# Zeroing, load order and batch 1's routing moved in the opening of a fused LoRA/MoE kernel, with TensorE multiplying zeros there

### What does this kernel compute?

```python
xn = layernorm(x)                               # x: 2 x 1024 x 512, fp32
# s: a quantised (NF4, blocks of 64) block with LoRA
attn = (lin(xn, 0) + lin(xn, 1) + lin(xn, 2)) / 3     # lin = x @ dequant(codes).T + LoRA
x1 = xn + lin(attn, 3)
h = silu(x1 @ Wg) * (x1 @ Wu)                   # 512 -> 1792, both with LoRA
s = x1 + h @ Wd                                 # with LoRA
# g: 3 experts (tanh, gelu, silu), 2 per batch, chosen by the batch's first token
ratio = mean|xn[:, 307:]| / (mean|xn[:, :307]| + 1e-8)
scores = softmax([xn, ratio] @ gate_w + gate_b); top_val, top_idx = top_k(scores, 2)
moe = sum_i top_val[..., i] * (act_j(xn @ w1[j] + b1[j]) @ w2[j] + b2[j]),  j = top_idx[:, 0, i]
out = x + s * silu(moe)
```

### What does the change do?

`lora` and `stack` are zeroed on VectorE instead of GpSimd, as its last memsets at the start. `busy(n)` issues n matmuls of 128x128 by 512 on the zeroed `stack` into bank 7 and is called with 20 ahead of the first transpose and with 12 ahead of the expert passes. The two halves of the weight staging buffer are swapped, and W2's first load is issued after four transposes instead of eight. In the opening, statistics, scales and normalisation are interleaved in another way, and the scaled identities move behind. In the first pass `w_low(0, 1)` comes one tile earlier, statistics of batch 1 are spread, logits and factors come later, and each router product is issued behind its own tile. In the second pass batch 1's transposes and routers are spread over both halves. The decode steps are dealt anew, and each LoRA product is issued one slot ahead of its use. Only the file's core is shown.

```diff
         reg_b = sb("reg_b", [P, NST * D], F32)
         xs_first = reg_b[:, 0:HALF * D].rearrange("p (s d) -> p s d", d=D)
         wpair = reg_b[:, 4096:8192].bitcast(F16).rearrange("p (w h k f) -> p w h k f", w=2, h=2, k=KT)
-        wstage = reg_b[:, 0:4096].rearrange("p (w n) -> p w n", w=2)
+        wstages = reg_b[:, 0:4096].rearrange("p (w n) -> p w n", w=2)
+        wstage = [wstages[:, 1, :], wstages[:, 0, :]]
         x1T = reg_b[:, :].bitcast(F16).rearrange("p (h k t) -> p h k t", h=2, k=KT)
 
 
...
             VEC_FIRST += [(q, 1)] + after[0:1] + [(q, 2)] + after[1:2] + [(q, 3), (q, 4)] + after[2:3] + [(q, 5)]
             SCA_FIRST += [(q, e) for e in range(NTERM)] + ([(q - 1, HIGH)] if q > ATTN else [])
         MOE_TILES = 16 * 2 * B
-        SLOT_STEPS = [0, 0, 0, 4, 0, 0, 0, 0, 0, 0, 0, 2, 1, 2, 3, 2,
-                      0, 0, 1, 0, 0, 1, 3, 2, 2, 3, 4, 1, 0, 3, 3, 3,
-                      3, 0, 0, 0, 2, 3, 3, 3, 4, 4, 2, 2, 4, 4, 3, 4,
-                      2, 0, 0, 3, 2, 3, 2, 3, 4, 3, 3, 3, 3, 3, 3, 2,
-                      5, 4, 5, 4, 1,
-                      3, 3, 3, 2, 3, 3, 3, 3, 3, 2, 3, 3, 3, 3, 3, 2]
+        SLOT_STEPS = [0, 0, 0, 0, 0, 0, 0, 0, 0, 1, 1, 0, 1, 2, 2, 2,
+                      1, 1, 0, 0, 1, 3, 3, 3, 3, 3, 1, 2, 2, 3, 2, 3,
+                      1, 0, 0, 2, 3, 3, 3, 3, 0, 2, 4, 1, 4, 4, 4, 4,
+                      1, 2, 0, 2, 3, 3, 3, 3, 3, 3, 3, 3, 3, 3, 3, 3,
+                      5, 5, 4, 4, 1,
+                      3, 3, 3, 3, 3, 3, 3, 3, 3, 3, 3, 3, 3, 3, 3, 0]
         VEC_FIRST = dealt(VEC_FIRST, SLOT_STEPS)
         SCA_FIRST = followed(SCA_FIRST, VEC_FIRST)
 
...
         LORA_AT = {}
         lora_slot = {q: j for j, steps in enumerate(VEC_FIRST) for q, n in steps if n == LORA and has_lora(q)}
         for q, j in lora_slot.items():
-            before = lora_slot.get(q - 2 if q >= ATTN + 2 else None if q >= ATTN else q - 1 if q % 4 == 0 else q - 3, -3)
-            LORA_AT.setdefault(max(j - 2, min(before + 2, j - 1)), []).append(q)
+            LORA_AT.setdefault(j - 1, []).append(q)
 
 
 
...
             load_x(6)
             j = expert(0)
             load_b1(j, 0)
+            sp.wait_ge(xt_ps, 4)
+            load_w(j, 0, 1)
             sp.wait_ge(setup_done, 2)
             for p in range(4):
                 load_codes(p)
             sp.dma_start(ascl[:, :, :], attn_scales).then_inc(attn_in, 16)
+            load_scales_o(0)
             sp.wait_ge(xt_ps, HALF)
-            load_w(j, 0, 1)
-            load_scales_o(0)
             j = expert(1)
             load_w(j, 1, 0)
             load_b1(j, 1)
...
         def _(gp):
 
             gp.sem_inc(mix_free, 1)
-            nc.gpsimd.memset(lora[:, 0:5, :], 0.0).then_inc(lora_zero, 1)
-            nc.gpsimd.memset(stack[:, :], 0.0).then_inc(stack_zero, 1)
             gp.wait_ge(factors_hi, 2)
             gp.wait_ge(factors_lo, 2)
             for h in range(2):
...
 
             nc.scalar.activation(warm[:, :], epst[:, :], ACT.Sqrt)
             stds(0, 2)
+            absolute_raw(0)
+            absolute_raw(1)
             stds(2, 4)
-            absolute_raw(0)
             token_high(0)
-            absolute_raw(1)
+            absolute_raw(2)
             stds(4, 6)
-            absolute_raw(2)
             absolute_raw(3)
+            absolute_raw(4)
             stds(6, 8)
-            for t in range(4, HALF):
+            for t in range(5, HALF):
                 absolute_raw(t)
             for t in range(1, 4):
                 token_high(t)
...
                                                  bias=b1t[:, slot, f:f + 1], scale=1.0 / WS).then_inc(act_ready, 1)
                             if n == 0 and t in (1, 2):
                                 token_high(5 + t)
-                            if n == 0 and t in (3, 4):
-                                factor_high(t - 3)
-                            if n == 1 and t:
-                                token_high(HALF + t)
-                            if t == (5 if n == 0 else 1):
+                            if n == 0 and t in (4, 5):
+                                factor_high(t - 4)
+                            if n == 1 and t % 2:
+                                token_high(HALF + (t + 1) // 2)
+                            if t == (3 if n == 0 else 1):
                                 act.wait_ge(w_in[1], 16 * n + 16)
                                 w_high(1)
                             first_steps(g)
                 if n == 0:
                     exps(0)
                     stds(HALF, NST)
+                if n == 2:
+                    exps(1)
                 for s in range(8):
                     g = 16 * n + 8 + s
                     if s == 2 and n + 1 < 2 * B:
...
                         absolute(HALF + s, act32[:, s % ACT_BUFS, :])
                         if s == 4:
                             token_high(HALF)
-                    if n == 1 and s == 5:
-                        exps(1)
+                    if n == 1 and s in (1, 3, 5):
+                        token_high(HALF + 4 + (s + 1) // 2)
                     if slot == 0:
                         if s == 0:
                             act.wait_ge(mix_free, b + 1)
...
             vector.memset(epst[:, :], EPS)
             vector.memset(ones[:, :], 1.0)
             vector.memset(idx[:, :], 0).then_inc(setup_done, 2)
+            vector.memset(lora[:, 0:5, :], 0.0).then_inc(lora_zero, 1)
+            vector.memset(stack[:, :], 0.0).then_inc(stack_zero, 1)
             vec.sem_inc(usum, 3)
             vec.sem_inc(down_read, 4)
             for w in range(2):
...
                                             WS, wpair[:, 0, 0, k, :], ALU.mult,
                                             ALU.subtract).then_inc(first_w_ready if k + 1 < KT else w_ready[0], 1)
 
-            def pair(g):
-                stats(2 * g)
-                stats(2 * g + 1)
-                aggregate(2 * g, 2 * g + 2)
-
             def scales(g):
                 reciprocals(g, 2 * g, 2 * g + 2)
                 shifts(g, 2 * g, 2 * g + 2)
 
-            pair(0)
-            vec.wait_ge(eye_in, 16)
-            vector.tensor_scalar(ident3[:, :], ident[:, :], 3.0, None, ALU.mult)
-            vector.tensor_scalar(ident64[:, :], ident[:, :], WS, None, ALU.mult).then_inc(ident_ready, 1)
+            stats(0)
+            stats(1)
+            aggregate(0, 2)
+            stats(2)
             scales(0)
-            pair(1)
+            stats(3)
+            aggregate(2, 4)
+            normalise(0)
+            stats(4)
             scales(1)
-            normalise(0)
-            pair(2)
+            stats(5)
+            aggregate(4, 6)
             normalise(1)
+            stats(6)
             scales(2)
+            stats(7)
+            aggregate(6, 8)
             vec.wait_ge(router_in, 16 * 4)
             vector.tensor_scalar(gw6[:, :, 0:E], gw[:, :, :], WS, None, ALU.mult).then_inc(gw_ready, 1)
             vec.wait_ge(gw_ready, 1)
             vector.scalar_tensor_tensor(gw6[:, :, E:2 * E], gw[:, :, :], WS, gw6[:, :, 0:E], ALU.mult,
                                         ALU.subtract).then_inc(gw_ready, 1)
             token_low(0)
-            pair(3)
+            scales(3)
             normalise(2)
-            scales(3)
-            normalise(3)
             first_logits(0)
-            normalise(4)
-            normalise(5)
+            for t in range(3, 7):
+                normalise(t)
             abs_sums(0)
-            normalise(6)
+            vec.wait_ge(eye_in, 16)
+            vector.tensor_scalar(ident64[:, :], ident[:, :], WS, None, ALU.mult).then_inc(ident_ready, 1)
             choose(0)
             for t in range(1, 4):
                 token_low(t)
-            normalise(7)
             vec.wait_ge(idx_ready, 1)
             j = vec.value_load(idx[0:1, 0:1], min_val=0, max_val=E - 1)
             for k in range(KT):
                 first_w_low(j, k)
+            normalise(7)
             choose_second(0)
             token_low(4)
             token_low(5)
...
                                          ALU.subtract).then_inc(hmix_ready, 1)
                     if n == 0 and t in (1, 2):
                         token_low(5 + t)
-                    if n == 0 and t == 4:
-                        logits(0)
-                    if n == 0 and 2 <= t < 6:
-                        stats(HALF + 2 * t - 4)
-                        stats(HALF + 2 * t - 3)
+                    if n == 0 and t == 1:
+                        vector.tensor_scalar(ident3[:, :], ident[:, :], 3.0, None, ALU.mult).then_inc(ident_ready, 1)
+                    if t == (4 if n == 0 else 2):
+                        w_low(n, 1)
+                    if n == 0 and t in (1, 2, 3):
+                        stats(HALF + 2 * t - 2)
+                        stats(HALF + 2 * t - 1)
+                    if n == 0 and t in (4, 5):
+                        stats(HALF + 2 + t)
```

(58 more changed lines are left out.)

### Where does the old version spend its time?

How to read it: one execution, slowest core, us unless ns; L and a number is a source line. 1 busy time by engine, 2 the same in 40 slices (tenths; PEclk the granted TensorE clock), 3 DMA queues, 4 the chain that set the end, 5 groups by cost and what they waited for, 6 DMA issues and landing times.

```text
span 737.6 us, 10822 instructions
## 1 busy us (share of the span) xinstructions
PE 698.9 (95%) x3478; PEld 327.9 (44%) x3478; DVE 543.3 (74%) x947; ACT 399.1 (54%) x656; POOL 20.9 (3%) x29
## 2 busy tenths in 40 slices
PE   1797988999999999999999999999999999999996
PEld 0443444444444444455454444444444444444443
DVE  6667567898799895777777676766857677897644
ACT  3666856589876675576476363644535451521111
POOL 4005000000000000000000000000000000000000
PEclk9998999999999999999999999999999999999999
DMA  7646003424116221122122211111011244401111
GB/s 281 223 127 151 16 11 133 153 80 126 44 58 199 72 72 57 36 66 69 59 56 58 58 57 57 28 57 58 29 58 56 83 145 158 186 0 57 57 44 71
DMA packets 31605, 62.81 MB, mean 85 GB/s; under 512 B 4896, under 2 KB 5120, under 8 KB 31136
## 3 DMA queue, kind: packets, MB, share of 16 engines
q1 hardware_dynamic: 29744, 56.44, 23.7%
q0 software_dynamic: 1824, 5.91, 2.6%
HBM read 53.24 MB, written 9.09 MB: 85 GB/s over the span
## 4 chain that ended last, share of the span: by engine, by line
PE 79%; DVE 11%; ACT 5%; issue 3%; DMA 1%; DVEq 0%; SPq 0%; ACTq 0%
PE ps L1241 25%; PE ps L1242 25%; PE ps L1243 25%; DVE suma L931 4%; ACT term L586 2%; PE ps L1253 1%; PE ps L1433 1%; DVE bst L801 1%; ACT reg_d L674 1%; DVE reg_d L1070 1%; DMA reg_b<-in_w 1%; PE ps L1295 1%; DVE reg_b L970 1%; DVE reg_a L828 1%; DVE suma L933 1%
## 5 line engine op out<-in xcount | busy, mean ns | idle before, releaser
L586 ACT ACTIVATE term<-codes,tbias 128x512 f32<-128x512 int32 x290 | 190.2, 714 | 7.1 <-DVE suma L931 6.9
L1241 PE MATMUL ps<-reg_b,reg_c 128*128 (+1 forms) x448 | 170.0, 379 | 0.0
L1243 PE MATMUL ps<-reg_b,reg_c 128*128 (+1 forms) x448 | 169.9, 379 | 0.0
L1242 PE MATMUL ps<-reg_b,reg_c 128*128 (+1 forms) x448 | 169.9, 379 | 0.0
L931 DVE SCALAR_TENSOR_TENSOR suma<-term,suma 128x512 f32<-128x512 f32 x174 | 119.5, 687 | 20.2 <-ACT term L586 16.2
L1142 DVE SCALAR_TENSOR_TENSOR reg_d<-ps,reg_d 128x512 f32<-128x512 f32 x56 | 38.6, 690 | 91.2 <-PE ps L1243 79.2
L733 ACT ACTIVATE reg_d<-reg_d 128x512 f16<-128x512 f32 x56 | 35.4, 631 | 112.8 <-DVE reg_d L1142 112.8
L1241 PE MATMUL ps<-reg_c,reg_d 128*128 128x512 f16 x224 | 85.0, 379 | 0.0
L1243 PE MATMUL ps<-reg_c,reg_d 128*128 128x512 f16 x224 | 85.0, 379 | 0.0
L1242 PE MATMUL ps<-reg_c,reg_d 128*128 128x512 f16 x224 | 85.0, 379 | 0.0
L729 ACT ACTIVATE reg_d<-ps 128x512 f32<-128x512 f32 x56 | 33.3, 594 | 76.4 <-PE ps L1243 76.4
(11 more groups left out here) (186 smaller groups left out, 890.2 us busy)
## 6 DMA issues: line engine op xcount, KB each, us to landing
codes<-in_unit_codes SPq DMA_DIRECT2D x42, 256.0 KB, 2.7
scl<-in_unit_scales SPq DMA_DIRECT2D x84, 128.0 KB, 3.0
reg_b<-in_w SPq DMA_DIRECT2D x7, 1024.0 KB, 6.7
codes<-in_attn_codes SPq DMA_DIRECT2D x16, 256.0 KB, 2.6
m_store<-reg_c POOLq DMA_DIRECT2D x2, 2048.0 KB, 8.5
reg_c<-in_w SPq DMA_DIRECT2D x4, 768.0 KB, 10.6
reg_c<-in_x SPq DMA_DIRECT2D x2, 1024.0 KB, 14.3
reg_b<-in_x SPq DMA_DIRECT2D x3, 512.0 KB, 5.9
```

The source lines that it names most:

```text
L586: nc.scalar.activation(term[:, e, :], codes_k, ACT.Relu, bias=tbias[:, ws, e:e + 1], scale=NF4_TERMS[e][0] * (WS if ws else 1.0)).then_inc ...
L1241: mm(dst, stationary(0), moving(0), start=first, stop=False)
L1242: mm(dst, stationary(0), moving(1), start=False, stop=False)
L1243: return mm(dst, stationary(1), moving(0), start=False, stop=last)
```

### What were the times without the change?

| what | before |
|---|---|
| median of 3 runs | 738.25 us |
| the profiled execution, its own time | 739.23 us |
| its span | 737.6 us |
| TensorE busy (PE) | 698.9 us, 95% |
| VectorE busy (DVE) | 543.3 us, 74% |
| ScalarE busy (ACT) | 399.1 us, 54% |
| GpSimd busy (POOL) | 20.9 us, 3% |
| mean granted TensorE clock | 0.988 |
| matmuls | 3478 |

### What was expected?

The prediction took TensorE, busy 95% of the span, to bound the kernel: +1 - 1.3 - 4.6 - 6.8 = -11.7 us, with about 2 us returning, leaves -9.7 us: 728.5 us, range 723.5 to 736.

### Faster or slower?

Run time went down by 1.2%.

The changed kernel takes 730.2 us (median of 4 runs, 728.69 to 730.86) against 738.95 us for the kernel before on the same chip. The ratio is 0.988, 95% interval 0.9856 to 0.9904: faster, by 1.2% or about 9 us.

What follows compares the result with a forecast made beforehand.

Steps and rivals of the forecast that it cites:

- The opening: Start of the kernel, with both memsets moved to VectorE and the identity scaling taken out of that place: put at +1 us.
- GpSimd's rate: Opening, if VectorE fills no faster than GpSimd: the first tile's chain starts some 4 us later and wins back under 3.
- The second case: Opening, if VectorE fills twice as fast as GpSimd: the opening gets about 1 us shorter.
- Zeros for the clock: Start of the experts: zero multiplications give TensorE full clock, matmuls 0.22 us apart instead of 0.43; about 1.3 us back.
- First hole: First pass, 37.9 to 41.0 us: one router per tile fills the gap of the seven-router burst; 2.9 + 1.7 = 4.6 us.
- Second hole: First pass, W2's low half at 60.4 us: less VectorE work ahead ends a 4.7 us wait and 2.1 us slowness; 6.8 us.
- About 2 us to return: Between 160 and 200 us, VectorE and TensorE nearly full: postponed work returns as waits on decode pieces, about 2 us.

### Why was the prediction right on the time, and where it was wrong?

The forecast was 728.5 us (723.5 to 736), faster; 730.2 us was measured. The main cause of the gain is the one named: two holes in the first expert pass. Between 37.9 and 40.8 us TensorE used to do 1.3 us of router products and wait for the last token, and ahead of the pass's second half it waited 4.7 us for the low half of W2, each time with slow matmuls behind. With the burst of routers and the old order of VectorE and ScalarE in that pass put back together and all else left as changed, the kernel took 739.05 us beside 740.19 for the kernel before, ratio 0.9977 (0.9951 to 1.0004), where the change has 0.988: about four fifths of the gain are gone, and by the interval it may be all. The steps, in the prediction's order:

- **The opening: "+1 us", against 1.3 us won.** The wrong term is VectorE's fill rate, and with it the sign. I had two cases, GpSimd's rate (8.1 us for both tiles) and twice that rate, and took a value between them. The second case holds: `stack` took 5.86 us on GpSimd and takes 2.94 us on VectorE. The trace shows both memsets as uint32 with half as many elements, 1280 and 3456, from 1.72 to 6.45 us, 1.0 ns for an element with the gaps. The Trainium skill says in "VectorE: DVE Perf Modes", section "Zero memsets can be issued as uint32 (trn2)", that a zero memset of VectorE over 2-byte elements can be issued at 4 bytes an element, and that a memset takes one cycle per element whatever the type; the trace agrees on the form, and the halved elements go with the halved time. Taking the scaled identities out gave what was said: the fp16 one, which took 2.86 us beside GpSimd's memset, takes 0.22 us now. The Trainium skill says in "SBUF — State Buffer", section "Who interferes with whom", that a `tensor_scalar` of VectorE in a two-port mode and an operation of GpSimd block each other for a whole instruction; the first scaling, which ends at 9.06 us just behind GpSimd's memset at 8.98 us, fits that, and no run tests it alone.
- **Zeros for the clock: 1.3 us back.** What it said of the matmuls holds: they start 0.22 us apart at once, where the seven first ones took 1.4 us more before. What the sum left out is the price. The 20 multiplications end at 13.3 us and hold the first transpose back; with no zeros at all the first expert starts 1.75 us earlier (24.80 us) and loses 2.9 us to the slow rate, so it is 1.2 us behind at the second half of the pass. That kernel took 731.9 us beside 737.73 for the kernel before, ratio 0.9914 (0.9885 to 0.9942), an interval that overlaps the one of the change. The 12 ahead of the first expert hold the clock alone: with only the 20 left out the first expert starts at 24.6 us and at full rate, and the kernel took 730.8 us, ratio 0.9899 (0.9871 to 0.9926). So the 20 are worth nothing that these runs can resolve, and for all the zeros together they leave open anything from nothing to a few us.
- **First hole: 4.6 us.** Right in kind, too large by about 1 us. Of the 2.9 us that it called the hole, 1.3 us were router products, which the changed kernel still multiplies, one tile at a time; only the wait of 1.5 us and the slow stretch of 1.7 us could be won. With the burst alone put back TensorE waited 1.7 us and ran eight matmuls slowly, 1.7 us more; counted from the first expert's start the span was 3.7 us longer, and the ratio was 0.9944 (0.9923 to 0.9965).
- **Second hole: 6.8 us.** Right as a reading of the kernel before, but not a cost of its own: with the old order of VectorE and ScalarE alone put back TensorE waited 2.3 us instead of 4.7, with 1.7 us of slow matmuls behind; the span was 3.6 us longer, and the ratio was 0.9916 (0.9893 to 0.9939). With the burst put back too the wait was 3.25 us, since VectorE's block of work begins later behind the hole; why the kernel before waited 1.4 us more still was not tested. Together the two cost 9.1 us in the profiled executions, where the sum had 11.4 us.
- **"About 2 us to return".** This is the worst-sized step: 7.0 us of 16.3 us came back. I looked for it in decode work that VectorE had put off. About 2 us did return there, as a wait of 2.1 us for a decoded piece at 187 us, where 0.3 us stood before. But 4.8 us came back in the second half of pass 2, with no engine full: SyncE issued W1 of pass 3 only at 102.7 us, behind a load of attention codes that waited for a merge; ScalarE idled 4.9 us for it with two token tiles behind, and TensorE waited for their routers 1.4 and 3.8 us. In the kernel before, that load went out at 119.0 us and ScalarE waited 6.3 us for it, but no token stood behind it: by the traces, the change made the late load matter by moving three token tiles into this half. About 0.9 of the 4.8 us is the work that moved with them. With those weights issued ahead of that load the kernel took 723.8 us beside 737.73 for the kernel before, ratio 0.9801 (0.9772 to 0.983).
- **What the sum left out.** Pass 1's W2 half and pass 2's W1 half became 2.2 and 3.2 us shorter. The first is the slow stretch that the prediction had put with the second hole, so only the second is new. It comes with batch 1's transposes: waits of 0.8 and 2.0 us have become one of 0.7 us, and three of the seven transposes have moved into the next half, where their time is spent instead. This was read from the traces and not tested alone.

The time came out near the forecast by luck, because the errors nearly cancel: in the profiled executions the opening was 2.3 us better and pass 2's W1 half 3.2 us better than thought, the rest of pass 1 was 0.9 us worse, and the return was 5 us larger.

### What carries over to other kernels?

When a hole closes, read where every engine stands a few stages later, the DMA queue too: a queue that keeps its order, with a waiting load in front of a weight load, is a dependency that no data demands, and it starts to cost when work is moved behind it. Count in a hole only the waiting, not work that must be done anyway (1.3 of 2.9 us here). The lengths of holes that lie one behind the other on the same engines are not simply added; undo them one by one and together. Filling idle time of TensorE with zeros won here at most the slow stretch behind it (1.4 us in the kernel before, 2.9 us with the new opening), and the 20 in front of the first transpose gave 2.0 us of it away by holding the first expert back.

### What did the runs show of the hardware?

A matrix of zeros raises the granted rate too: of the 20 multiplications from 6.6 us on, the first ones started 0.43 us apart and the last ones 0.22, the two levels of 1.2 and 2.4 GHz. It didn't last: after 3.4 us of waiting the granted clock was 0.50 between 19 and 21 us, and the 16 multiplications of the transposes from 18.4 us on took 3.65 us, against 3.84 us in the kernel without zeros.

The same wait doesn't always have the same consequence. In seven profiles TensorE waits 2.1 us for the same decoded piece in pass 4. In three of them (no zeros at all, the 20 left out, pass 3's weights ahead) eight matmuls behind it started 0.43 us apart, 1.7 us more; in four (the change itself, the burst back, the old order back, both back) none did. In pass 2 seven to thirteen matmuls ran slowly behind the same wait of 3.75 us, in five profiles. The Trainium skill says in "TensorE: Matmul & The Clock Gate", section "Part 1: The HAM clock gate (the "warmup" mystery)", that the point at which the clock rises varies from run to run with where the first matmul falls; that its fall varies too is seen in these profiles. So differences of some 2 us between two single profiles of this kernel say nothing about the edit.
